# A graph layer's node update on one core: count terms of the gates as bf16 rows on TensorE, sums transposed from their table, loops unrolled

## The chip, the cores and the metric

The kernel runs on one core of a Trainium2 chip. The metric is the device time of one execution in microseconds. A core has TensorE (PE, whose weight loads the profile lists as PEld), VectorE (DVE), ScalarE (ACT), GpSimd (POOL) and SyncE (SP, here an issuer of DMAs); they run in parallel and meet at semaphores.

## What is computed

3125 nodes with 256 features, 50000 edges with 64 features. The reference, cut to what matters:

```python
h = jnp.maximum(_layernorm(x, axis=-1), 0.0)
edge_in = jnp.concatenate([h[row], h[col], edge_attr], axis=-1)
msg = jax.nn.relu(edge_in @ W1.T + b1) @ W2.T + b2
agg = jax.ops.segment_sum(msg, row, num_segments=h.shape[0])
gx = agg @ W_ih.T + b_ih
gh = h @ W_hh.T + b_hh
r = sigmoid(xr + hr); z = sigmoid(xz + hz)      # thirds of gx and gh
n = tanh(xn + r * hn)
return x + (1.0 - z) * n + z * h
```

## The kernel before

Nodes lie in 25 blocks of 128 (`NB`). Edges are sorted by the block of their node into 416 tiles of 128 (`NT`). The order on each engine is written out by hand; only semaphores tie the engines together.

**Start (about 0 to 40 us).** PE counts edges per bin, and folds W2 into W_ih (`fold_weights`, which fills `wc_s`). `fold_bias` (L1089) multiplies b2 into W_ih in the same way, with b2 spread over 128 columns; ACT copies the result to `cb_s` (L962, L963). A chain of small DVE and PE operations then works out where each bin starts.

**Sorting (about 40 to 331 us).** 196 superchunks: DVE compares lane codes, PE gathers rows by a product with that mask (L1169), ACT moves them from PSUM (`move`, L917), POOL scatters them to DRAM (L507, an indirect DMA each). Between them PE makes, for each node block, the transposed h, the products for the messages (`pq`, L1188 and L1190) and the n part of gh (`gn`). Biases enter as products of `ones_r` with `brow`, two fp32r rows that hold the high and the low part of each bias (L1190, L1196, L1212).

**Edge loop (about 338 to 870 us).** For each tile POOL issues one indirect gather (L521) from a table of 16 slots; PE transposes (L1263, L1264), adds the terms (L1272 to L1275), and sums the messages by node (`node_sums`, L1282, fp32); DVE adds the gathered rows (L813) and adds the sums into the table `xs` (L822); ACT copies and applies relu (L1000, L1004). Each row of `xs` has 256 sums and, in column `H`, the count of the node's edges. Among the tiles PE makes the r and z parts of gh, 46 half products of `hidden` (L1210, then L1212 for the bias); 4 more lie ahead of the loop. They go to DRAM (`spill`).

**Node update (about 870 to 963 us).** It begins once all sums are added (`s_added`). For block b:

- ACT copies the sums out of `xs` (L1028, `copy_sums`), PE transposes the copy (L1311), ACT moves the transposed sums to `sT` (L1034).
- PE multiplies them by `wc_s`: 512 columns for r and z (L1321), 256 for n (L1325), and adds the bias of n with `ones_r` and `brow` (L1327). Each fp32 product shows in the profile as two records.
- DVE adds count times `cb_s` to the loaded hidden part (`hidden_part`, L850, 512 columns), adds that to the r and z product (L863), and adds count times `cb_s` to the n product (L865). ACT takes the sigmoid (L1038); DVE multiplies r by hn (L870), adds (L878); ACT takes tanh (L1042).
- POOL subtracts n from h (L529), DVE multiplies by z (L874), POOL adds x and the rest (L534, L537), SP stores (L423) and loads x and hidden parts of later blocks (L375, L379).

DVE's order in a step is L863(b), L865(b), L850(b+1), L870(b), L874(b-1), L878(b). PE's is the transposition of block b+3, then all products of block b+1. The first six steps and the last seven are written out, twelve between them run in a loop (`Fori`) of two turns.

## Time and profile before

| | |
|---|---|
| median of 3 runs | 961.87 us (960.7 to 972.91) |
| the profiled execution's own time | 964.82 us |
| its span in the trace | 963.1 us |
| busy share of the span: PE, DVE, ACT, POOL | 94%, 76%, 54%, 71% |

Idle time in the profile is followed by an arrow to what ended it. In the page, PE's share of busy time includes pipelined matmuls, whose ends are modelled, so a busy PE need not be PE at its peak. The profiled execution lies 2.95 us above the median.

### The profile page before, as it was taken

How to read it: one execution, taken by the hardware profiler on the slowest of the kernel's cores; microseconds unless marked ns; L12 is line 12 of the kernel's file. 1: busy time of each engine (PE TensorE's matmuls, PEld its weight loads, DVE VectorE, ACT ScalarE, POOL GpSimd, SP SyncE). 2: the span in 40 equal slices, each digit the busy share in tenths (PEclk: the TensorE clock that was granted, in tenths of full speed). 3: DMA queues.
4: the chain of work that ended last, by engine and by line, in shares of the span. 5: the costliest groups of instructions: out<-in, count | busy, mean ns of one | idle time of the engine just before them, and what ended most of it. 6: DMA issues, size and time to landing. Idle time of an engine off the chain costs nothing.

```text
span 963.1 us, 22161 instructions
## 1 busy us (share of the span) xinstructions
PE 908.1 (94%) x5687; PEld 723.7 (75%) x5687; DVE 729.4 (76%) x2196; ACT 518.5 (54%) x1365; POOL 688.1 (71%) x719
## 2 busy tenths in 40 slices
PE   5899899997999799999999999999999999998995
PEld 3676676765777578888888888888888888984553
DVE  8899657774677257777777777777777777877998
ACT  1356545663466445565555555555555555654442
POOL 7477666766667677777777777777777777754777
PEclk9589869997799879999999999999999999999998
DMA  9757757765676586666676666666666666773783
GB/s 290 230 181 215 222 173 219 210 214 173 196 219 212 169 253 174 186 182 178 168 245 182 179 176 178 177 174 185 181 176 171 172 176 168 216 81 94 234 238 106
DMA packets 128897, 182.34 MB, mean 189 GB/s; under 512 B 16320, under 2 KB 95232, under 8 KB 128784
## 3 DMA queue, kind: packets, MB, share of 16 engines
q0 software_dynamic: 33216, 90.48, 32.8%
q1 hardware_dynamic: 91072, 86.02, 31.1%
q10 hardware_dynamic: 4496, 4.47, 1.6%
q8 instruction: 56, 0.92, 0.4%
q14 instruction: 57, 0.47, 0.2%
HBM read 120.64 MB, written 60.25 MB: 188 GB/s over the span
## 4 chain that ended last, share of the span: by engine, by line
PE 65%; DVE 11%; DMA 10%; issue 7%; POOL 3%; ACT 2%; DVEq 1%; SPq 0%; POOLq 0%; ACTq 0%
PE bank L1282 16%; DMA sorted_rows<-arena,dest_i 8%; PE bank L1169 7%; PE bank L1272 7%; PE bank L1274 5%; PE bank L1273 4%; PE bank L1275 4%; PE bank L1210 4%; PE bank L1188 4%; PE bank L1263 3%; PE bank L1264 2%; DVE arena L870 2%; POOL sorted_rows L507 2%; PE bank L1212 1%; DVE arena L579 1%
## 5 line engine op out<-in xcount | busy, mean ns | idle before, releaser
L521 POOL DMA_INDIRECT arena<-q_table,didx x416 | 394.9, 949 | 130.2 <-issue 110.9
L507 POOL DMA_INDIRECT sorted_rows<-arena,dest_i x196 | 204.5, 1043 | 93.7 <-issue 39.5
L1004 ACT ACTIVATE arena<-arena 128x256 f32<-128x256 f32 x416 | 173.9, 418 | 180.5 <-DVE arena L813 179.9
L1282 PE MATMUL bank<-arena,arena_r 128*128 128x257 f32 x832 | 247.8, 379 | 2.6 <-ACT arena L1004 2.5
L822 DVE TENSOR_TENSOR xs<-xs,bank 128x257 f32 x416 | 175.6, 422 | 57.9 <-PE bank L1282 21.9
L813 DVE TENSOR_TENSOR arena<-bank,arena 128x256 f32<-128x256 f32 x416 | 173.7, 417 | 60.4 <-PE bank L1275 55.3
L1169 PE MATMUL bank<-arena_r 128*112 128x130 f32 x1176 | 174.5, 297 | 4.3 <-DVE arena_r L665 4.3
L1000 ACT ACTIVATE arena_r<-bank 128x256 fp32r<-128x256 f32 x416 | 153.8, 370 | 42.0 <-PE bank L1264 42.0
L665 DVE TENSOR_SCALAR arena_r<-lane_code,code 128x336 fp32r<-128x336 f32 x392 | 137.8, 399 | 50.8 <-PE bank L1169 49.5
L1169 PEld LDWEIGHTS bank<-arena_r 128*112 128x112 f32 x1176 | 147.0, 196 | 31.0 <-issue 13.8
L917 ACT ACTIVATE arena<-bank 112x390 f32<-112x390 f32 x196 | 96.2, 498 | 133.1 <-PE bank L1169 107.3
L1263 PE MATMUL bank<-ident_r,arena_r 128*128 128x128 f32 x416 | 164.5, 396 | 2.5 <-DVE arena_r L807 2.5
L1272 PE MATMUL bank<-w1c_hi,arena_r 128*128 128x256 f32 x416 | 147.2, 354 | 0.0
L1282 PEld LDWEIGHTS bank<-arena,arena_r 128*128 128x128 f32 x832 | 127.0, 188 | 4.2 <-ACT arena L1004 3.6
L807 DVE TENSOR_SCALAR arena_r<-iota_f,arena_r 128x128 fp32r<-128x128 f32 x416 | 127.5, 308 | 0.0
L1274 PE MATMUL bank<-p_tab,arena_r 128*128 x416 | 117.5, 282 | 0.0
L1273 PE MATMUL bank<-w1c_lo,arena_r 128*128 128x256 f32 x416 | 117.3, 282 | 0.0
L1275 PE MATMUL bank<-p_tab,arena_r 128*128 x416 | 116.8, 281 | 0.0
L1264 PE MATMUL bank<-ident_r,arena_r 128*128 128x128 f32 x416 | 95.6, 230 | 0.0
L1273 PEld LDWEIGHTS bank<-w1c_lo,arena_r 128*128 128x128 f32 x416 | 79.3, 191 | 0.1
L1264 PEld LDWEIGHTS bank<-ident_r,arena_r 128*128 128x128 f32 x416 | 58.8, 141 | 27.2
L1274 PEld LDWEIGHTS bank<-p_tab,arena_r 128*128 128x128 f32 x416 | 78.7, 189 | 0.0
(193 smaller groups left out, 1236.0 us busy)
## 6 DMA issues: line engine op xcount, KB each, us to landing
arena_r<-sorted_rows SPq DMA_DIRECT2D x104, 260.0 KB, 3.3
spill<-room SPq DMA_DIRECT2D x50, 256.0 KB, 3.1
arena<-in_ea SPq DMA_DIRECT2D x24, 512.0 KB, 5.3
arena<-q_table,didx POOLq DMA_INDIRECT x416
room<-spill SPq DMA_DIRECT2D x13, 512.0 KB, 3.9
arena<-spill SPq DMA_DIRECT2D x12, 512.0 KB, 4.0
xs<-in_x ACTq DMA_DIRECT2D x1, 3200.0 KB, 24.8
q_table<-q_tmp SPq DMA_DIRECT2D x25, 128.0 KB
```

What stands on the lines that cost most here:

```text
L507: pool.indirect_dma_start(out=sorted_rows, out_offset=bass.IndirectOffsetOnAxis(ap=dest_i[:, kc, c:c + 1], axis=0), in_=rowout[0:LN, s % 8 ...
L521: pool.indirect_dma_start(out=gath[:, t % NG, :], out_offset=None, in_=q_table, in_offset=bass.IndirectOffsetOnAxis(ap=didx[:, t % SR:t % ...
L813: V.tensor_tensor(pre[:, t % 4, :], ps_pre[t % 3][:, 0:H], gath[:, t % NG, :], ALU.add).then_inc(pre_ready, 1)
L822: V.tensor_tensor(s, s, ps_seg[t % 2][:, 0:SW], ALU.add).then_inc(s_added, 1)
L1004: A.activation(m_t[:, t % 4, 0:H], pre[:, t % 4, :], ACT.Relu).then_inc(m_ready, 1)
L1169: last = T.matmul(ps_sort[s % 4][0:LN, g * ROW:(g + 1) * ROW], picks[:, (2 * s + i) % (2 * PR), g * LN:(g + 1) * LN], rows[:, kc % 2, t % ...
L1263: T.transpose(bk[:, 0:P].bitcast(F32R), srt[:, g, at:at + P], ident_r[:, :])
L1264: T.transpose(bk[:, P:2 * P].bitcast(F32R), oh[:, t % 8, :], ident_r[:, :]).then_inc(tr_psum, 1)
L1272: T.matmul(acc, tT[:, t % 4, 0:P], w1c_hi[:, :], start=True, stop=False)
L1273: T.matmul(acc, tT[:, t % 4, 0:P], w1c_lo[:, :], start=False, stop=False)
L1274: T.matmul(acc, tT[:, t % 4, P:2 * P], p_tab[:, bass.ds(off, H)], start=False, stop=False)
L1282: T.matmul(ps_seg[t % 2][:, 0:SW], oh[:, t % 8, :].bitcast(F32), m_t[:, t % 4, :], start=True, stop=True).then_inc(seg_psum, 1)
```

## The change

The gates' biases, and the product of the counts with the folded b2, become one product on TensorE: weights `counts[:, b, :]`, 9 rows of bf16, and columns `gate_rows`, 9 rows of bf16. Rows 0 to 2 and 3 to 5 of `counts` are the high and the low part of the count, rows 6 to 8 are ones; `gate_rows` holds the three bf16 parts of W_ih·b2 twice, in rows 0 to 2 and 3 to 5, and those of the summed biases in rows 6 to 8. `rest` adds it to both accumulations of each block, so DVE has L850 and L865 no more, PE has no bias product in `hidden` (L1212) and none at L1327. The sums are transposed straight from `xs`; the counts are transposed once, cut into high and low part by ACT and DVE, and moved into their rows by six DMAs on SP at the head of the update. Nine DMAs move `gate_rows`, in SP's queue in the sorting. `fold_bias` becomes `edge_gates`: 12 products of one column. ACT fills `counts` with ones (9 partitions by 3200) in the sorting. The loops of the update are written out.

```diff
+            def move_gates():
+                sp.wait_ge(gates_cut, 3)
+                for row in range(9):
+                    sp.dma_start(gate_rows[row:row + 1, :].rearrange("a (p c) -> a p c", p=P),
+                                 gate_cut[:, row // 6, row % 3, :]).then_inc(gates_moved, 16)
...
+                if s == 5 * 2 * J:
+                    move_gates()
...
+            sp.wait_ge(ones_set, 1)
+            for row in range(6):
+                if row % 3 == 0:
+                    sp.wait_ge(count_lo_made if row else count_hi_made, 1)
+                sp.dma_start(counts[row:row + 1, :, :], (count_lo if row >= 3 else count_hi)[:, :]).then_inc(counts_moved, 16)
...
+            def gates():
+                dve.wait_ge(edge_gates_psum, 1)
+                link(V.tensor_copy(gates_s[:, 0, :], bank[0][:, 0:G3 // P]))
+                V.tensor_copy(gate_cut[:, :, 0, :], gates_s[:, :, :]).then_inc(gates_cut, 1)
+                for i in range(2):
+                    dve.wait_ge(gates_cut, i + 1)
+                    link(V.tensor_tensor(gate_rest[:, :, :], gate_rest[:, :, :] if i else gates_s[:, :, :],
+                                         gate_cut[:, :, i, :], ALU.subtract))
+                    V.tensor_copy(gate_cut[:, :, i + 1, :], gate_rest[:, :, :]).then_inc(gates_cut, 1)
...
+            dve.wait_ge(count_hi_made, 1)
+            V.tensor_tensor(count_lo[:, :], bank[7][0:NB, H:H + P], count_hi[:, :], ALU.subtract).then_inc(count_lo_made, 1)
...
+            for b in range(NB):
+                gate_sum(b)
+                if b >= 1:
+                    gated(b - 1)
+                new_sum(b)
+            gated(NB - 1)
...
-            act.wait_ge(wc_psum, 3)
-            A.activation(cb_s[:, 0:512], bank[0][:, :], ACT.Copy)
-            A.activation(cb_s[:, 512:G3], bank[5][:, 0:256], ACT.Copy).then_inc(wc_ready, 1)
...
+                    if kc == 6 and c == 4:
+                        A.activation(counts[:, :, :], ones[0:9, 0:1].unsqueeze(2).to_broadcast([9, NB, P]), ACT.Copy
+                                     ).then_inc(ones_set, 1)
...
+            act.wait_ge(counts_psum, 1)
+            A.activation(count_hi[:, :], bank[7][0:NB, H:H + P], ACT.Copy).then_inc(count_hi_made, 1)
...
-                for lo, n, one in ((0, 512, bank[0]), (512, 256, bank[5])):
+                for m in range(G3 // P):
                     for c in range(2):
-                        last = T.matmul(one[:, 0:n], b2_s[:, c:c + 1].to_broadcast([P, P]), wih_s[:, c, lo:lo + n],
+                        last = T.matmul(bank[0][:, m:m + 1], wih_s[:, c, m::G3 // P], b2_s[:, c:c + 1],
                                         start=(c == 0), stop=(c == 1))
...
-                T.matmul(one[:, 0:H], h_T, whh_s[:, c, lo:lo + H], start=(c == 0), stop=False)
+                last = T.matmul(one[:, 0:H], h_T, whh_s[:, c, lo:lo + H], start=(c == 0), stop=(c == 1))
                 if c == 1:
-                    T.matmul(one[:, 0:H], ones_r[:, :], brow[:, H + lo:2 * H + lo], start=False, stop=True
-                             ).then_inc(gh_psum, 1)
+                    last.then_inc(gh_psum, 1)
...
+            T.transpose(bank[7][0:NB, H:H + P], xs_b[:, :, H], ident[:, :]).then_inc(counts_psum, 1)
...
+            def rest(b, one, lo, n):
+
+                T.matmul(one[:, 0:n], counts[:, b, :], gate_rows[:, lo:lo + n], start=False, stop=True
+                         ).then_inc(gx_psum if lo else rz_psum, 1)
+
+            for b in range(3):
+                sums_T(b)
+            products(0)
+            pe.wait_ge(gates_moved, 9 * 16)
+            pe.wait_ge(counts_moved, 6 * 16)
+            rest(0, ps_rz[0], 0, 512)
+            rest(0, ps_n[0], 512, 256)
+            for b in range(1, NB):
+                if b + 2 < NB:
+                    sums_T(b + 2)
+                products(b)
```

TensorE at the head of the node update, before: products of block 0, transpositions of blocks 2 and 3, products of block 1.

```order
L1321 MATMUL bank2<-wc_s,arena 128x512 [waits sT_ready]
L1321 MATMUL bank2<-wc_s,arena 128x512
L1325 MATMUL bank5<-wc_s,arena 128x256 x2
L1327 MATMUL bank5<-brow,ones_r 128x256
L1311 MATMUL bank0<-ident,arena 128x128 [waits sT_ready,s_copied]
L1311 MATMUL bank0<-ident,arena 128x128
L1311 MATMUL bank1<-ident,arena 128x128 [waits sT_ready,s_copied]
L1311 MATMUL bank1<-ident,arena 128x128
L1321 MATMUL bank3<-wc_s,arena 128x512 [waits sT_ready]
L1321 MATMUL bank3<-wc_s,arena 128x512
L1325 MATMUL bank6<-wc_s,arena 128x256 x2
L1327 MATMUL bank6<-brow,ones_r 128x256
```

The same place in the changed kernel; ahead of it stand the transposition of the counts (L1292) and those of the sums of blocks 0 to 2.

```order
L1310 MATMUL bank2<-wc_s,arena 128x512 [waits sT_ready]
L1310 MATMUL bank2<-wc_s,arena 128x512
L1310 MATMUL bank5<-wc_s,arena 128x256 x2
L1316 MATMUL bank2<-gate_rows,counts 128x512 [waits counts_moved,gates_moved]
L1316 MATMUL bank5<-gate_rows,counts 128x256
L1298 MATMUL bank1<-ident,xs 128x128 [waits sT_ready]
L1298 MATMUL bank1<-ident,xs 128x128
L1310 MATMUL bank3<-wc_s,arena 128x512 [waits sT_ready]
L1310 MATMUL bank3<-wc_s,arena 128x512
L1316 MATMUL bank3<-gate_rows,counts 128x512
L1310 MATMUL bank6<-wc_s,arena 128x256 x2
L1316 MATMUL bank6<-gate_rows,counts 128x256
```

A block has two products from `counts` where it had one from `ones_r`: one follows the 512 columns, one the 256. Only block 0 has both at its end, behind a wait for the DMAs, and the transpositions of block 3 and all of block 1 are queued behind that wait.

The SP queue at the head of the node update in the changed kernel, behind the loads of the first three hidden parts.

```order
L397 DMA room<-spill 128x1024 x2
L448 DMA counts<-count_hi 1x25x128 [waits count_hi_made,ones_set]
L448 DMA counts<-count_hi 1x25x128 x2
L448 DMA counts<-count_lo 1x25x128 [waits count_lo_made]
L448 DMA counts<-count_lo 1x25x128 x2
L397 DMA room<-spill 128x1024 [waits hn_ready] x2
```

Before, the third of the loads was followed at once by the next hidden part, whose wait is for POOL's L529; now six transfers of 25 pieces of 256 bytes each lie between them.

## Rows read from the trace of the kernel before

**Rows 1.** Page, part 4: shares of the chain that ended last, by engine.

```profile
PE 65%; DVE 11%; DMA 10%; issue 7%; POOL 3%; ACT 2%; DVEq 1%; SPq 0%; POOLq 0%; ACTq 0%
```

**Rows 2.** Windows: us, busy us of PE, PEld, DVE, ACT, POOL; clock, DMA.

```profile
225.00:249.00 24.00, 18.76 (x73) 13.58 (x73) 11.08 (x30) 8.89 (x20) 14.71 (x16) 0.55 0.54 168
345.00:870.00 525.00, 521.32 (x3543) 454.68 (x3541) 406.27 (x1340) 303.77 (x874) 389.23 (x411) 1.00 0.65 178
```

**Rows 3.** Source L521 (min, median, max ns; first and last start us).

```profile
L521 POOL DMA_INDIRECT arena<-q_table,didx x416: 942/947/1017, 337.8 to 858.2; - x139
```

**Rows 4.** Timeline of POOL: start us, us, operation, idle before it.

```profile
839.45 0.95 POOL L521 DMA_INDIRECT arena<-q_table,didx  x1 [0.30 <-DVE arena L813]
```

**Rows 5.** Chain in order of time, end of the edge loop: start us, us, what.

```profile
858.24 8.58 DMA arena<-q_table,didx
...
870.07 0.42 ACT arena L1028
...
871.51 1.98 PE bank L1321 x4
```

**Rows 6.** Chain in order of time, a half product of `hidden` and the next tile.

```profile
648.30 0.31 PE bank L1212
648.61 0.21 PE bank L1263
...
649.88 0.06 PE bank L1263
```

**Rows 7.** Timeline of PE, one block of the update.

```profile
881.34 0.44 PE L1311 MATMUL bank<-ident,arena 128*128 128x128 f32 x2
881.61 1.88 PE L1321 MATMUL bank<-wc_s,arena 128*128 128x512 f32 x4
883.33 1.03 PE L1325 MATMUL bank<-wc_s,arena 128*128 128x256 f32 x4
884.29 0.38 PE L1327 MATMUL bank<-brow,ones_r 2*128 2x256 f32 x1
884.60 0.44 PE L1311 MATMUL bank<-ident,arena 128*128 128x128 f32 x2
```

**Rows 8.** Timeline of PE in the sorting: bf16 products of 49 rows, and neighbours.

```profile
290.94 0.28 PE L1138 MATMUL bank<-arena,ones_b 128*128 128x128 bf16 x2
291.15 0.39 PE L1144 MATMUL bank<-group_start_T,three_b 49*128 49x256 bf16 x2
291.46 0.81 PE L1169 MATMUL bank<-arena_r 128*112 128x130 f32 x6
```

**Rows 9.** Timeline of DVE, L863 of block 1 and of block 24.

```profile
877.11 0.68 DVE L863 TENSOR_TENSOR arena<-bank,room 128x512 f32<-128x512 f32 x1
...
954.78 0.68 DVE L863 TENSOR_TENSOR arena<-bank,room 128x512 f32<-128x512 f32 x1
```

**Rows 10.** Groups of DVE by line and form, 877 to 955 us: busy us, mean ns.

```profile
L870 DVE TENSOR_TENSOR arena<-arena 128x256 f32<-128x256 f32 x12 | 11.4, 946 | 0.0
L850 DVE SCALAR_TENSOR_TENSOR arena<-cb_s,xs,arena 128x512 f32<-128x512 f32 x12 | 10.8, 896 | 0.0
```

**Rows 11.** DMA issues: times, KB each, median us from issue to landing.

```profile
brow<-bias_cut SPq DMA_DIRECT2D x2, 5.0 KB, 3.4
```

**Rows 12.** Timeline of SP: one issue in the update.

```profile
892.56 0.43 SPq L423 DMA_DIRECT2D out<-arena  x1
```

**Rows 13.** Timeline of the start, all engines.

```profile
19.43 4.45 PE L1093 MATMUL bank<-arena,b_s 128*128 128x512 f32 x8
...
22.28 1.06 ACT L910 ACTIVATE arena_r<-arena 128x1024 fp32r<-128x1024 f32 x1
...
23.67 0.20 DVE L615 TENSOR_REDUCE extent<-reach 128x1 f32<-128x49 f32 x1
23.92 0.30 PEld L1111 LDWEIGHTS bank<-extent,q_tmp 128*128 128x128 f32 x2
```

**Rows 14.** Source L507 (min, median, max ns; first and last start us).

```profile
L507 POOL DMA_INDIRECT sorted_rows<-arena,dest_i x196: 936/945/2039, 39.8 to 330.8; - x196
```

More of the change, by code:

```diff
@@ L537, in finish @@
                 pool.tensor_tensor(o_t[:, r, :], o_t[:, r, :], upd[:, r, :], ALU.add).then_inc(o_ready, 1)
-            def update_step(turn, j):
-                b = turn * UB + j
-                stored = turn * (16 * UB // 3) + 16 * (j // 3)
-                finish(b, j, None if isinstance(stored, int) and stored == 0 else stored, stored + 16)
-            for j in range(UB):
-                update_step(0, j)
-            with pool.Fori(1, NB // UB - 1) as turn:
-                for j in range(UB):
-                    update_step(turn, j)
-            for j in range(UB + 1):
-                update_step(NB // UB - 1, j)
+            for b in range(NB):
+                finish(b, b % UB)
         @block.vector
@@ L765, in _ @@
                             variances(batch_a)
+                        if c == 7:
+                            gates()
                     for b, at in blocks_at(s):
@@ L891, in _ @@
+            for b in range(NB):
+                gate_sum(b)
+                if b >= 1:
+                    gated(b - 1)
+                new_sum(b)
+            gated(NB - 1)
         @block.scalar
@@ L1053, in _ @@
-            for b in range(2):
-                copy_sums(b, b)
-            for b in range(3):
-                sums_T(b, b)
-                copy_sums(b + 2, b + 2)
-            for j in range(UB):
-                update_step(0, j)
-            with act.Fori(1, NB // UB - 1) as turn:
-                for j in range(UB):
-                    update_step(turn, j)
-            for j in range(UB + 1):
-                update_step(NB // UB - 1, j)
+                A.activation(nn[:, b % 3, :], nn[:, b % 3, :], ACT.Tanh).then_inc(n_ready, 1)
@@ L1068, in _ @@
+            for b in range(3):
+                sums_T(b)
+            for b in range(NB):
+                sigmoid(b)
+                if b + 3 < NB:
+                    sums_T(b + 3)
+                tanh(b)
         @block.tensor
@@ L1104, in _ @@
                     fold_weights(1)
-            fold_bias()
+            edge_gates()
             pe.wait_ge(consts_ready, 1)
@@ L1195, in gn @@
                 if c == 1:
[L1196 removed]
+                    T.matmul(acc, ones_r[:, :], brow[:, H:2 * H], start=False, stop=True).then_inc(gn_psum, 1)
             def hidden(b, part, c):
@@ L1313, in sums_T, with products @@
                 last.then_inc(sT_psum, 1)
-            def products(b, j):
+            def products(b):
+                r = b % 3
                 pe.wait_ge(sT_ready, b + 1)
-                if not is_int(b, 3):
-                    pe.wait_ge(gx_read, b - 2)
-                r = j % 3
-                for c in range(2):
-                    last = T.matmul(ps_rz[r][:, :], sT[:, r, c * P:(c + 1) * P], wc_s[:, c, 0:512],
-                                    start=(c == 0), stop=(c == 1))
-                last.then_inc(rz_psum, 1)
-                for c in range(2):
-                    T.matmul(ps_n[r][:, 0:H], sT[:, r, c * P:(c + 1) * P], wc_s[:, c, 512:G3],
-                             start=(c == 0), stop=False)
-                T.matmul(ps_n[r][:, 0:H], ones_r[:, :], brow[:, 4 * H:5 * H], start=False, stop=True).then_inc(gx_psum, 1)
@@ L1329, in update_step @@
-            def update_step(turn, j):
-                b = turn * UB + j
-                if not (isinstance(b, int) and b + 3 >= NB):
-                    sums_T(b + 3, j + 3)
-                if not (isinstance(b, int) and b + 1 >= NB):
-                    products(b + 1, j + 1)
-            for b in range(2):
-                sums_T(b, b)
-            products(0, 0)
-            sums_T(2, 2)
-            for j in range(UB):
-                update_step(0, j)
-            with pe.Fori(1, NB // UB - 1) as turn:
-                for j in range(UB):
-                    update_step(turn, j)
@@ L1345, in _ @@
-            for j in range(UB + 1):
-                update_step(NB // UB - 1, j)
+                if b >= 3:
+                    pe.wait_ge(n_sum, b - 2)
+                if b == 2:
+                    pe.wait_ge(count_lo_made, 1)
+                for one, lo, n in ((ps_rz[r], 0, 512), (ps_n[r], 512, 256)):
+                    for c in range(2):
+                        T.matmul(one[:, 0:n], sT[:, r, c * P:(c + 1) * P], wc_s[:, c, lo:lo + n], start=(c == 0), stop=False)
+                    if b > 0:
+                        rest(b, one, lo, n)
```

173 lines of the change are left out of this document (69 added, 104 removed).

## The prediction, made before the changed kernel ran

> **What bounds the kernel now.** I read the page first. Its chain that ended last gives PE 65% [rows 1], and the windows show PE busy for 521.32 of the 525 us of the edge loop [rows 2]. That reads as a TensorE bound, and the change takes 46 bias products out of this loop. So the next view was the one line that feeds it, POOL's gather L521: 416 issues, the first at 337.8, the last at 858.2 [rows 3]. That is 520.4 / 415 = 1.254 us from start to start. The timeline shows 0.95 of work and 0.30 between [rows 4]; 1.25, which is the same as the mean over the whole loop. POOL therefore never waited longer than its own gap of 0.30, even where the row names DVE as releaser. The chain at the end confirms it: the last gather, issued at 858.24, takes 8.58 to land, and a few steps behind it the node update begins at 870.07 [rows 5]. PE only keeps pace.
>
> The node update runs from 870.07 to the end of the span, 963.1. Its cycle on DVE is (954.78 − 877.11) / 23 = 3.377 us, the starts of L863 of block 1 and of block 24 [rows 9]. PE's own cycle is 884.60 − 881.34 = 3.26 [rows 7]: 0.27 from the transpositions to L1321, 1.72 for its four records, 0.96 to L1327, 0.31 to the next block. So DVE sets the pace there, by only 0.12 us. No step of the mean is left over for the loop's branches; writing the loops out is worth 0.
>
> **The change, part by part.**
>
> *Bias products of the edge loop (L1212).* One takes 0.31 on PE's chain, and the next tile's L1263 takes 0.21 where it takes 0.06 without it [rows 6]: 0.46 each, 21.2 us for 46. All of it lies beside POOL's issues, which don't change and wait for nothing that PE sets. I cost it at 0; were the gathers no cover, it would be a gain of 21.2.
>
> *DVE in the update.* L850 (0.90) and L865 go; L850 alone takes DVE's cycle from 3.377 to at most 2.5 [rows 9, 10]. L870 stands at 0.95 [rows 10]. DVE stops being the bound. What is next is PE, at 3.26 if nothing changed there. `gated(b-1)` now stands ahead of L870(b) and waits for POOL's subtraction; it has PE's whole cycle for that, and POOL's three operations wait behind it. I add nothing.
>
> *PE in the update.* L1327 goes; two products of 9 rows in bf16 come, 512 and 256 columns. No row has 9 rows; two bounds stand near. Below, the bf16 products of 49 rows in the sorting [rows 8]: two of 128 columns before them need 0.21 to the next start, the two of 256 need 0.31, so 256 more columns cost 0.10, about one column a cycle at 2.4 GHz, and 0.10 is left over at each side of the visit to 49 rows. Above, L1327 with 2 rows in fp32r [rows 7]: its 256 columns stream in 0.11 but 0.31 pass, 0.20 behind it; ahead of it 0.96 − 0.86 = 0.10 (L1325's four records at half of the 0.43 of L1321's); and the transpositions take 0.27 for two streams of 0.11, 0.06 more. A visit costs 0.36 besides its stream by L1327, and 0.10 + 0.10 + 0.06 = 0.26 by the 49 rows. The new ones are bf16, so I take 0.26. Cycle: 1.72 + 0.86 + 0.21 for what stays, 0.21 + 0.11 for the new streams, 2 × 0.26: 3.63. With 0.36 it is 3.83, with nothing besides the streams 3.11. At 3.63 PE is the bound, and 23 cycles less two transpositions of 0.21 (the last blocks have none) make 83.1 against 77.7: **+5.4**.
>
> The rows show a halt at each change of row count, ahead of and behind it [rows 7, 8]. The Trainium skill's TensorEngine Tiling (Array Packing), Key Properties, says that changing the tiling mode, not just the tile, drains TensorE; by that rule, on which the trace agrees (0.10 at each side), this change doubles the drains of a block from two to four and speaks against itself, at 3.63 or more; without it the cycle would be 3.11.
>
> *Head of the update.* Before, 870.07 to 871.51 pass from the first copy to L1321 [rows 5]. Now the transposition of the counts and ACT's copy of them take the place of the copies of sums; I take them as equal. Block 0's fp32 passes end at 871.5 + 2.58 = 874.1. The high part of the counts is ready about half of those 1.44 us in, 870.8. SP issues six DMAs at 0.43 [rows 12]; the last begins at 870.8 + 5 × 0.43 = 872.95. The nearest landing is that of `brow`, also to one partition: 3.4 [rows 11], so 876.35. PE waits 2.2 us there, and all products of block 1 are queued behind it. Then both rests (0.32 of stream, 0.2 of halts): 876.9. Transpositions 0.27, passes 1.72, rest 0.31, and some 0.3 to DVE give 879.5 for block 1's L863, where it was 877.11: **+2.4**. Bounds: +0.3 if the six land before PE gets there (only block 1's rest is added), +6 if each issue takes 0.9.
>
> *Drain.* From the last L863 to the end pass 963.1 − 954.78 = 8.3 us. L865 and the other block's L874 no longer stand between its steps: **−0.5**, bounds 0 and −0.95, a whole L870.
>
> *Ahead of the edge loop.* `fold_bias` took 4.45 and ended just ahead of L1111 at 23.92, which waited for DVE's L615, done at 23.87 [rows 13]. `edge_gates` has 24 loads for 24 records; at the 0.15 of L1111's two it takes 3.6, at half clock 7.2: 0 to +2.7, I take 0.3. ACT's fill of 3200 elements: L910 has 1.06 for 1024 [rows 13], so at most 3.3 in ACT's queue, with the moves of the sorting, and so POOL's scatters, behind it. POOL scatters every (330.8 − 39.8) / 195 = 1.49 [rows 14] where its issue alone would allow about 1.25, and eight buffers lie between ACT and it; 0 to +3.3, I take 0.5. SP's nine DMAs, 9 × 0.43 = 3.9, delay the stores and the load of edges behind them, whose users lie several superchunks on: 0 to +3.9, I take 0.2. The work of `gates()` on DVE is small and lies beside a wait for ACT. Together **+1.0**.
>
> **Sum.** 5.4 + 2.4 − 0.5 + 1.0 = +8.3. The profiled execution, span 963.1 and own time 964.82, would become 971.4 and 973.1. It lies 2.95 above the median, so the median goes from 961.87 to 970.2.
>
> **The rivals.**
>
> *A, products of few rows cost only their stream.* PE's cycle is 3.11 and DVE's lower, so the update gains: 23 × 3.11 − 0.4 = 71.1, −6.6, and with the other terms −3.7: 958.2. For it: the halts may belong to fp32r. Against: the 49 rows are bf16 and halt too. The skill's TensorE: Matmul & The Clock Gate, "Why this matters for your kernels", has a single product of 32 rows take the time of one of 128, which is this case.
>
> *B, the edge loop was PE's.* Then the 21.2 us come off: 949.0. For it: PE's 65% and 521 of 525 us. Against: 415 issues without one wait.
>
> *C, slower by over 2%: the clock.* From 225 to 249 us the granted clock was 0.55 of full, with PE busy for only 18.76 of 24 us [rows 2]. If the wait for the counts, right behind the sparse end of the edge loop, brings such a stretch (1.2 GHz) into the update, where PE is now the bound, it costs 0.45 × 24 = 10.8: 981.0. It decides from a stretch of 24 us on. Against: the clock held through the same sparse end before, 1.00 over the whole loop [rows 2].
>
> *D, the sorting pays in full.* ACT's fill or SP's nine DMAs add 3 to 4 more: 974.
>
> **How the numbers follow.** Forecast 0.60, its own range 966 to 975 (halts of 0.2 to 0.36); A 0.14; B 0.05; C 0.08; D 0.13. The range leaves out B, C and a part of A: 959 to 977. What a measurement of this kernel can tell from no change is about 2%, that is below 942.6 or above 981.1. None of A, B, D or the forecast passes it; only half of C does, and mishaps together: faster 0.01, same 0.94, slower 0.05.
>
> **What would show it.** L521 still at 1.254 from start to start and last issued 520 us behind the first; PE now with gaps in the edge loop. In the update a cycle near 3.63 on PE, with DVE waiting for the product of the counts; a wait for the counts' DMAs of about 2 us at its head. If L521 waits, or the loop gets shorter, the reading of the bound is wrong; a cycle of 3.2 or less makes A right; an update as long as before makes the price of the halts wrong.

## The result, and the profile after

| | kernel before | changed kernel |
|---|---|---|
| median (us) | 961.29 (960.22 to 972.91, 4 executions) | 980.96 (977.53 to 991.32, 4 executions) |
| ratio | | 1.0253, 95% interval 1.0183 to 1.0323 |
| profiled execution: time, span | 964.82, 963.1 | 977.53, 975.8 |
| first and last scatter | 39.8, 330.8 | 41.3, 336.0 |
| first and last gather | 337.8, 858.2 | 342.9, 862.5 |
| last gather to the end | 104.9 | 113.3 |

Slower by 2 to 2.5%, outside the range. (The tables' ratios leave the slowest executions of each kernel out, the medians don't.) The two profiled spans differ by 12.7 us: +1.5 up to the first scatter, +3.7 in the sorting, −0.1 up to the first gather, −0.8 in the edge loop and +8.4 in the update.

The two source views of the changed kernel, its scatter (L522) and its gather (L536); the columns are as in [rows 3], below them what ended POOL's idle time ahead of them:

```profile
L522 POOL DMA_INDIRECT sorted_rows<-arena,dest_i x196: 936/942/1969, 41.3 to 336.0; - x196
```

```profile
L536 POOL DMA_INDIRECT arena<-q_table,didx x416: 942/946/1017, 342.9 to 862.5; - x139
  issue: 114.8, 377
  DVE arena L828: 11.0, 36
```

The gathers take 519.6 us, against 520.4 in [rows 3]: 1.252 us a tile. The windows show what PE did meanwhile, and what it does in the update (columns as in [rows 2]):

```profile
345.00:870.00 525.00, 509.93 (x3507) 456.03 (x3508) 406.62 (x1344) 301.38 (x877) 392.31 (x415) 0.99 0.65 181
881.00:967.00 86.00, 86.00 (x279) 39.81 (x278) 54.10 (x95) 33.36 (x70) 51.03 (x69) 1.00 0.62 184
```

In the edge loop PE has 11 us less to do and the loop ends when it did. In the update PE has not one gap in 86 us. The page's chain has changed its shares accordingly; beside PE 65% in [rows 1]:

```profile
PE 48%; POOL 16%; DMA 13%; issue 12%; DVE 6%; ACT 4%; DVEq 1%; SPq 1%; POOLq 0%; ACTq 0%
```

The loop keeps its pace; where PE has gaps, the chain now runs over POOL. PE's timeline for one block of the update, against [rows 7]:

```profile
899.35 0.44 PE L1298 MATMUL bank<-ident,xs 128*128 128x128 f32 x2
899.63 1.88 PE L1310 MATMUL bank<-wc_s,arena 128*128 128x512 f32 x4
901.44 0.38 PE L1316 MATMUL bank<-gate_rows,counts 9*128 9x512 bf16 x1
901.76 1.13 PE L1310 MATMUL bank<-wc_s,arena 128*128 128x256 f32 x4
902.82 0.28 PE L1316 MATMUL bank<-gate_rows,counts 9*128 9x256 bf16 x1
903.03 0.44 PE L1298 MATMUL bank<-ident,xs 128*128 128x128 f32 x2
```

The cycle is 903.03 − 899.35 = 3.68 us. The four wide records take 1.81 to the next start where 1.72 stood. The 9-row products take 0.32 for 512 columns and 0.21 for 256, each 0.10 more than the columns alone. The narrow records, with a 9-row product on either side, take 1.06, which is 0.20 over half of 1.72. VectorE now waits for that product in every block (source view of L869, first and last starts, and what ended its idle time):

```profile
L869 DVE TENSOR_TENSOR arena<-bank,room x13: 692/692/693, 881.0 to 967.8; 128x512 f32<-128x512 f32 x13
  PE bank L1316: 30.6, 25
```

The chain in order of time at the head of the update (start us, us, what), where [rows 5] ended:

```profile
873.48 0.44 DVE xs L837
873.91 0.04 issue
873.96 0.43 PE bank L1292
...
874.47 0.28 ACT count_hi L1028
874.78 0.04 issue
874.82 0.83 SPq L448
...
877.86 0.66 SPq L448
```

One window holds the stretch in which PE transposes the counts and begins on block 0's products. Its granted clock is 0.50, the lower of the two levels (1.2 GHz):

```profile
871.70:878.50 6.80, 5.89 (x14) 3.05 (x14) 1.27 (x4) 1.42 (x4) 0.00 (x0) 0.50 0.02 3
```

The timeline of PE shows what that comes to, and the start of the kernel, where L1079 stands in place of the 4.45 us of L1093 in [rows 13]:

```profile
880.55 0.48 PE L1316 MATMUL bank<-gate_rows,counts 9*128 9x512 bf16 x2 [0.66 <-DMA counts<-count_lo]
```

```profile
19.26 5.48 PE L1079 MATMUL bank<-b_s,arena 128*128 128x1 f32 x24
24.60 0.65 PE L1094 MATMUL bank<-groups,before_bin 128*128 128x49 f32 x2
25.05 0.55 PE L1097 MATMUL bank<-extent,q_tmp 128*128 128x1 f32 x2
```

L1097 starts at 25.05, L1111 stood at 23.92: +1.1 here, +1.5 at the first scatter. The clock fell to half in the middle of L1079, at 21.8. Its weight loads in the half ahead of that (the first line), and all 24 in e7, further down, which ran at half clock throughout:

```profile
L1079 PEld LDWEIGHTS bank<-b_s,arena x12: 297/317/317, 19.2 to 21.7; 128*128 128x128 f32 x12
L1079 PEld LDWEIGHTS bank<-b_s,arena x24: 316/317/333, 25.9 to 31.1; 128*128 128x128 f32 x24
```

The median load takes 317 ns in both, so the clock is not what sizes these products.

One stretch of the sorting stands out. Windows of the changed kernel, and then of the kernel before, at the same place (the stretch begins some 2 us into the first window and ends some 2 us into the second):

```profile
118.70:156.20 37.50, 36.62 (x141) 27.16 (x143) 16.81 (x46) 15.23 (x35) 18.38 (x20) 0.53 0.52 159
156.20:193.70 37.50, 35.32 (x229) 25.96 (x231) 26.61 (x75) 22.30 (x50) 25.60 (x25) 0.97 0.64 199
```

```profile
118.70:156.20 37.50, 36.69 (x202) 27.17 (x201) 23.60 (x65) 19.55 (x44) 25.14 (x25) 0.78 0.62 198
156.20:193.70 37.50, 35.64 (x239) 26.01 (x238) 28.36 (x82) 23.40 (x54) 26.83 (x26) 1.00 0.71 210
```

PE is as busy in all four (35.3 to 36.7 of 37.5 us), but at a granted clock of 0.53 (half, 1.2 GHz) it finishes 141 records where it finishes 229 at 0.97. The sorting depends on PE, so it depends on the clock.

### The profile page after: what moved, and what is told of

It is laid out like the page before. It is cut to its first block, busy times and chain, and to the rows that moved or that the text cites. A ratio compares the mean times of both kernels' runs of the same rounds, so it can differ in the third digit from the quotient of the medians.

```text
span 975.8 us, 21870 instructions
## 1 busy us (share of the span) xinstructions
PE 914.6 (94%) x5656; PEld 731.6 (75%) x5679; DVE 704.9 (72%) x2153; ACT 512.0 (52%) x1340; POOL 677.8 (69%) x719
## 4 chain that ended last, share of the span: by engine, by line
PE 48%; POOL 16%; DMA 13%; issue 12%; DVE 6%; ACT 4%; DVEq 1%; SPq 1%; POOLq 0%; ACTq 0%
POOL arena L536 16%; PE bank L1155 10%; DMA arena<-q_table,didx 8%; PE bank L1310 7%; PE bank L1268 6%; PE bank L1174 5%; DMA sorted_rows<-arena,dest_i 4%; PE bank L1258 3%; PE bank L1180 2%; PE bank L1196 2%; PE bank L1259 2%; PE bank L1261 2%; PE bank L1260 2%; DVE arena L828 2%; DVE arena L582 1%
## 5 line engine op out<-in xcount | busy, mean ns | idle before, releaser
L536 POOL DMA_INDIRECT arena<-q_table,didx x416 | 394.1, 947 | 130.2 <-issue 114.8
L522 POOL DMA_INDIRECT sorted_rows<-arena,dest_i x196 | 204.9, 1045 | 96.8 <-issue 35.9
L1268 PE MATMUL bank<-arena,arena_r 128*128 128x257 f32 x832 | 252.9, 385 | 14.4 <-ACT arena L1006 14.1
L1155 PE MATMUL bank<-arena_r 128*112 128x130 f32 x1176 | 180.2, 303 | 2.7 <-DVE arena_r L668 2.6
L1155 PEld LDWEIGHTS bank<-arena_r 128*112 128x112 f32 x1176 | 151.9, 202 | 30.1 <-issue 15.4
L1249 PE MATMUL bank<-ident_r,arena_r 128*128 128x128 f32 x416 | 170.5, 410 | 3.3 <-DVE arena_r L822 3.3
L1250 PE MATMUL bank<-ident_r,arena_r 128*128 128x128 f32 x416 | 95.1, 229 | 0.0
```

The lines of the kernel that those rows point to most:

```text
L522: pool.indirect_dma_start(out=sorted_rows, out_offset=bass.IndirectOffsetOnAxis(ap=dest_i[:, kc, c:c + 1], axis=0), in_=rowout[0:LN, s % 8 ...
L536: pool.indirect_dma_start(out=gath[:, t % NG, :], out_offset=None, in_=q_table, in_offset=bass.IndirectOffsetOnAxis(ap=didx[:, t % SR:t % ...
L1155: last = T.matmul(ps_sort[s % 4][0:LN, g * ROW:(g + 1) * ROW], picks[:, (2 * s + i) % (2 * PR), g * LN:(g + 1) * LN], rows[:, kc % 2, t % ...
L1249: T.transpose(bk[:, 0:P].bitcast(F32R), srt[:, g, at:at + P], ident_r[:, :])
L1250: T.transpose(bk[:, P:2 * P].bitcast(F32R), oh[:, t % 8, :], ident_r[:, :]).then_inc(tr_psum, 1)
L1268: T.matmul(ps_seg[t % 2][:, 0:SW], oh[:, t % 8, :].bitcast(F32), m_t[:, t % 4, :], start=True, stop=True).then_inc(seg_psum, 1)
```

## The experiments

Two questions: is the update's loss what the few-row products cost, and where do the other microseconds come from, which the forecast did not have? The first theory for the second was that ACT's fill of ones (L979, 2.85 us at 115.0, just ahead of that stretch) starves PE and so brings the half clock.

**e1: the fill behind the sorting.**

```diff
-                    if kc == 6 and c == 4:
-                        A.activation(counts[:, :, :], ones[0:9, 0:1].unsqueeze(2).to_broadcast([9, NB, P]), ACT.Copy
-                                     ).then_inc(ones_set, 1)
...
+            A.activation(counts[:, :, :], ones[0:9, 0:1].unsqueeze(2).to_broadcast([9, NB, P]), ACT.Copy
+                         ).then_inc(ones_set, 1)
```

> The changed kernel with one edit: ACT's fill of counts stands behind the sorting instead of at its superchunk 52. Theory (the fill starves TensorE, whose clock then falls and the sorting loses some 12 us, of which 5 to 6 stay): the last scatter goes back from 336 us to about 331, no half-clock stretch of 37 us from 119 on, and the time falls by 5 to 15 us to 966 to 972. Rival (start, the nine DMAs, or chance of the clock): no change, 977 to 985.

Measured: median 975.24, ratio 1.0141 (0.9985 to 1.0296). In its profile the last scatter started at 335.3, and a half-clock stretch of 58 us began at 83.9. Moving the fill removed neither.

**e2: the kernel before with such a fill at the same place.**

```diff
+                    if kc == 6 and c == 4:
+                        for i in range(3):
+                            if i:
+                                act.wait_ge(filled, i)
+                            A.activation(scratch[:, :], ones[0:9, 0:1].to_broadcast([9, 1067]), ACT.Copy).then_inc(filled, 1)
```

> The kernel before with a fill of the same length (three of 1067 elements on 9 partitions into a scratch tile) at the same place of ACT's queue. Theory: 5 to 15 us slower than before, 966 to 975, with a half-clock stretch from near 120 us. Rival: within 3 us of before.

Measured: ratio 1.0007 (0.9932 to 1.0083); last scatter 328.2. The fill ends at 112.7 us; behind it come 3.4 us at half clock (from 114.8), not 37, and the clock is 1.00 from 118.2 to 150. The theory of the fill fell with these two.

**e3: the kernel before without its bias products in the edge loop.** It leaves the biases of r and z out of its output.

```diff
-                    T.matmul(one[:, 0:H], ones_r[:, :], brow[:, H + lo:2 * H + lo], start=False, stop=True
-                             ).then_inc(gh_psum, 1)
+                    last.then_inc(gh_psum, 1)
```

> The kernel before without the bias product of the r and z parts of gh (L1212), so these biases are missing from its output. Theory (POOL's gathers set the edge loop): within 3 us of before, gathers still 1.254 us apart. Rival (TensorE sets it): 15 to 21 us faster, 940 to 947.

Measured: ratio 1.0064 (0.9997 to 1.013). Its gathers:

```profile
L521 POOL DMA_INDIRECT arena<-q_table,didx x416: 942/946/1013, 330.0 to 849.4; - x139
```

519.4 us without the products. With them it is 520.4 in the kernel before, 521.0 in e2 and 519.3 in e12, so they cost nothing that can be seen: the loop is POOL's.

**e4 and e14: all 128 rows.** `counts` and `gate_rows` get 128 partitions, the unused rows of `gate_rows` are zero, and ACT's fill of ones covers all 128; nothing else changes.

```diff
-        gate_rows = sb("gate_rows", [9, G3], BF16)
+        gate_rows = sb("gate_rows", [P, G3], BF16)
-        counts = sb("counts", [9, NB, P], BF16)
+        counts = sb("counts", [P, NB, P], BF16)
...
+                link(V.memset(gate_rows[:, :], 0.0))
```

> The changed kernel with counts and gate_rows on all 128 rows (ones times zero in rows 9 to 127), so that the added products no longer change the row count of TensorE. Theory (a change of row count costs 0.26 to 0.28 a visit): TensorE's cycle in the update falls from 3.68 to 3.15 to 3.25 us and the update by some 10 us. Rival (the second product costs by itself): cycle stays at 3.6 or more. The sorting is left as it is in the changed kernel.

> The 128-row variant of the changed kernel once more (the same start, transfers and fill as the changed kernel; only the number of rows in the last products differs, in the update). Its ten executions had a median of 107 us of half clock. Theory L: 105 to 125 us again, ratio 0.995 to 1.000, and the time lies about 13 us under the changed kernel's at the same half clock. Theory P: the excess shows here too, since nothing ahead of the update differs: 130 us or more, ratio 1.005 to 1.012.

Measured: e4 ratio 1.0002 (0.9945 to 1.006), e14 0.9975 (0.992 to 1.0031), half clock 107 and 115 us. PE in the update of e4:

```profile
904.85 1.88 PE L1311 MATMUL bank<-wc_s,arena 128*128 128x512 f32 x4
906.57 0.38 PE L1317 MATMUL bank<-gate_rows,counts 128*128 128x512 bf16 x1
906.78 1.03 PE L1311 MATMUL bank<-wc_s,arena 128*128 128x256 f32 x4
907.65 0.27 PE L1317 MATMUL bank<-gate_rows,counts 128*128 128x256 bf16 x1
907.76 0.38 PE L1299 MATMUL bank<-ident,xs 128*128 128x128 f32 x2
907.98 1.88 PE L1311 MATMUL bank<-wc_s,arena 128*128 128x512 f32 x4
```

From each start to the next pass 1.72, 0.21, 0.87, 0.11 and 0.22 us: 3.13 a block, against 3.68. The halts are gone, with fourteen times the rows: 1.81 is 1.72 again, 0.32 is 0.21, 1.06 is 0.87, 0.21 is 0.11 and the transpositions' 0.28 is 0.22. From the last gather to the end 99.9 us (e14: 100.2), 13 less than the changed kernel's 113.3.

The Trainium skill (TensorEngine Tiling (Array Packing), Key Properties) has a change of the tiling mode drain TensorE; the trace agrees in that about 0.10 us is lost ahead of and behind each 9-row product and not here. That a change of row count is such a change of mode is my reading; no run shows it. The Trainium skill's TensorE: Matmul & The Clock Gate, "Why this matters for your kernels", has a single product of 32 rows take the time of one of 128. The trace agrees for the records themselves (0.38 us for 512 columns, of nine rows and of 128), but not from start to start: 0.11 us for 256 columns of 128 rows, 0.21 for nine.

**e6: one visit to nine rows a block in place of two.**

```diff
-                    if b > 0:
-                        rest(b, one, lo, n)
+                if b > 0:
+                    rest(b, ps_rz[r], 0, 512)
+                    rest(b, ps_n[r], 512, 256)
```

> Both 9-row products of a block stand behind its four 128-row products, so the row count changes twice a block in place of four times. Theory H (each change of the row count halts TensorE for about 0.10 us): cycle in the update 3.68 - 0.20 = 3.48 us, gate sum of block 0 to block 24 about 83.5 us. Rival W (the rest of the cycle is the few-row products' own length and the change costs nothing): the cycle stays 3.6 to 3.7 us, 86 to 88 us. Rival D (VectorE, whose wait for the 512-column sum now ends later, becomes the bound): over 88 us.

```profile
910.65 0.44 PE L1298 MATMUL bank<-ident,xs 128*128 128x128 f32 x2
910.93 2.75 PE L1310 MATMUL bank<-wc_s,arena 128*128 128x512 f32 x8
913.61 0.49 PE L1317 MATMUL bank<-gate_rows,counts 9*128 9x512 bf16 x2
914.03 0.44 PE L1298 MATMUL bank<-ident,xs 128*128 128x128 f32 x2
```

The cycle is 914.03 − 910.65 = 3.38 us, against 3.68 with two visits and 3.13 with none (e4). The first visit to nine rows costs 0.25 and the second 0.30, so theory H, a little above its 0.20; VectorE's later wait did not become the bound. From block 0's gate sum to block 24's pass 86.8 us with two visits (881.0 to 967.8, and 86.8 again in e5, e13 and e16), 80.8 with one (890.4 to 971.2), 73.8 with none (889.1 to 962.9, and 73.8 again in e14). (Its one time, 980.56, says little, for its last scatter came at 345.3.)

**e5, e13, e16: the changed kernel again.** These are the runs on the second question.

> The changed kernel, unaltered, beside the kernel before in five rounds. Theory U (the change costs what its own places show: first scatter +1.5 us, last gather to the end 113.3 against 104.9 us, so about +10 us; where the sorting ends is chance, set by where the stretches at the lower granted clock fall): ratio 1.010 and between 1.004 and 1.016, and in the profile the last gather to the end again 112 to 114 us. Theory S (the change also lengthens the sorting in every execution, +3.7 us or more, and more besides): ratio 1.020 to 1.030, and the last scatter again near 336 us.

> The changed kernel, unaltered, once more. So far its ten executions had 121 to 198 us of half clock (twice the span by one minus the mean granted clock), median 139; sixty-four of the kernel before had 66 to 176, median 110. Theory L (that excess is largely chance, and the change itself costs what its own places show, about 8 us): this time a median of 105 to 120 us of half clock, some executions at 965 to 970 us, and a ratio of 1.005 to 1.012. Theory P (the changed kernel always has some 25 us more of half clock, each worth about 0.4 us): again a median of 130 us or more and a ratio of 1.018 to 1.027.

> The changed kernel, unaltered. In three sets of executions its half clock (twice the span by one minus the mean granted clock) had medians of 137, 141 and 116 us, the kernel before 100 to 118 in its sets. Theory L (the excess is mostly chance): median within 15 us of the kernel before's beside it, ratio 1.005 to 1.012. Theory P (some 25 us more belongs to the change): over 20 us more, ratio 1.015 or more.

| set | changed: median us, half clock | before: median us, half clock | ratio |
|---|---|---|---|
| e5 | 986.28, 141 | 962.32, 100 | 1.021 (1.0134 to 1.0287) |
| e13 | 973.51, 116 | 967.18, 110 | 1.0093 (1.004 to 1.0145) |
| e16 | 984.19, 133 | 967.66, 113 | 1.0133 (1.0015 to 1.0252) |

Half clock is the time that an execution spent at the lower level, reckoned as 2 × (1 − mean granted clock) × span; the table has the median over a set's executions. e5 went by theory S in its ratio, though its update (113.6 us) is theory U's; e13 went by L; e16 fell between (20 us more, 1.0133). The profiled executions of this one kernel show where the spread sits. Sources of the scatter in e5, e13 and e16:

```profile
L522 POOL DMA_INDIRECT sorted_rows<-arena,dest_i x196: 936/942/1901, 41.2 to 344.2; - x196
```

```profile
L522 POOL DMA_INDIRECT sorted_rows<-arena,dest_i x196: 936/942/2291, 41.3 to 333.7; - x196
```

```profile
L522 POOL DMA_INDIRECT sorted_rows<-arena,dest_i x196: 936/942/3112, 41.4 to 323.9; - x196
```

and the windows of e5 and e16 over their sorting (e5's ends with its first gather):

```profile
41.20:351.30 310.10, 293.75 (x1676) 219.26 (x1675) 206.40 (x615) 168.48 (x375) 200.72 (x197) 0.83 0.62 193
```

```profile
41.00:324.00 283.00, 264.96 (x1670) 197.54 (x1669) 205.03 (x614) 166.20 (x372) 200.74 (x196) 0.92 0.67 208
```

The same instructions take 303 us from first to last scatter at a clock of 0.83, 282 at 0.92. The start (41.2 to 41.4) and the update (113.3 to 113.6 from the last gather) stay put, and the gathers take 519.2 to 519.6 us. All of it is in the sorting.

Taken together, I put a line through span against half clock. The kernel before (114 executions): 922.5 + 0.381 × half clock, residues (the scatter about the line) 2.0 us. The changed kernel (28): 925.6 + 0.419 × half clock, residues 2.7. At 120 us of half clock, the lines give 968.3 and 975.9: **+7.6 us at equal half clock**. (The line of e4 and e14, 22 executions, 916.4 + 0.382 × half clock, gives 962.2, 6.1 under the kernel before. That of e3, 10 executions, gives 965.1, 3.2 under it: far from rival B's 21.2, and where these 3 us lie no run shows.) Means of half clock are 115.2 ± 2.5 (standard error) and 132.5 ± 6.0, 17 us more, which at 0.4 us each is +7. The two make the 14.7 us by which the means of the spans differ, 1.5%. A line is an adjustment and no experiment. What supports it is that e4's and e14's distance to the changed kernel by the lines, 13.7 us, is the 13.1 to 13.4 that their updates differ by in the profiles.

**e7 and e9: the 24 column products of the folded bias behind the placing of the tiles**

```diff
-            edge_gates()
             pe.wait_ge(consts_ready, 1)
...
             T.matmul(bank[4][:, 0:1], before_bin[:, :], tiles_f[:, :], start=True, stop=True).then_inc(tile_psum, 1)
+            edge_gates()
```

> The 24 one-column products of the folded bias (5.48 us in the changed kernel) are issued behind the product that places the tiles in place of behind the counting of bins. Theory E (they delay the first scatter because TensorE is on the path at their old place, and not at the new one, where it waits for VectorE): first scatter at 39.4 to 39.9 us as in the kernel before. Rival F (any place ahead of the first scatter costs as much, since VectorE's answer to TensorE's next product waits there too): first scatter 41 us or later, up to 43.

> The changed kernel with the 24 column products behind the placing of the tiles, timed (one execution of it so far: 965.42 us, clock 0.952). What is in question is why the changed kernel's ten executions had a mean granted clock of 0.902 to 0.938, while forty of the kernel before had 0.912 to 0.965, half of them 0.944 or more. Theory P (the column products right behind the counting of bins shift where TensorE's half-clock stretches begin, from 24.1 to 19.8 us, and so more of the sorting falls to half clock): mean clock back to a median of 0.94 or more, and although the first scatter is 3 us later than in the changed kernel the ratio to before is 1.008 to 1.018. Rival Q (the nine transfers and the fill inside the sorting do it): mean clock stays at 0.93, ratio 1.02 to 1.03.

Measured: first scatter at 44.4 in both, so rival F, and beyond its 43: 3 us worse than at their own place. e9's ratio is 1.0107 (1.0059 to 1.0154), its mean clock 0.946, that of the kernel before beside it 0.946; both figures are theory P's. (The stretches that its expectation puts at 24.1 and 19.8 us begin at 26.1 and 21.8 in the profiles' windows.) PE's timeline of e7 shows the wait that the change had filled, and that the new place had none so long:

```profile
23.12 0.63 PE L1093 MATMUL bank<-groups,before_bin 128*128 128x49 f32 x2 [3.74 <-DVE groups L612]
...
26.01 5.46 PE L1079 MATMUL bank<-b_s,arena 128*128 128x1 f32 x24
31.40 0.49 PE L1105 MATMUL bank<-clear_from,quarter 25*100 25x1 f32 x2
```

**e10, e11, e12: which part brings more half clock?** e10 puts the four wide products back at the start (its folded bias of the gates is then wrong), e11 has the nine transfers (`move_gates()`) and the fill behind the sorting, e12 is the kernel before with the column products in addition. The edits of e10 and of e12:

```diff
-                for m in range(G3 // P):
+                for lo, n, one in ((0, 512, bank[0]), (512, 256, bank[5])):
                     for c in range(2):
-                        last = T.matmul(bank[0][:, m:m + 1], wih_s[:, c, m::G3 // P], b2_s[:, c:c + 1],
+                        last = T.matmul(one[:, 0:n], b2_s[:, c:c + 1].to_broadcast([P, P]), wih_s[:, c, lo:lo + n],
                                         start=(c == 0), stop=(c == 1))
```

```diff
+                for m in range(G3 // P):
+                    for c in range(2):
+                        last = T.matmul(bank[5][:, 256 + m:257 + m], wih_s[:, c, m::G3 // P], b2_s[:, c:c + 1],
+                                        start=(c == 0), stop=(c == 1))
```

> The changed kernel with the 24 column products replaced by the four wide products that the kernel before had at this place (the folded bias of the gates is then wrong, its six columns are taken from a wide product; all later work is the changed kernel's). Theory P: TensorE's start is the kernel before's, so the first scatter returns to 39.4 to 39.9 us, the first long half-clock stretch begins at 24 us in place of 19.8, the mean clock returns to a median of 0.94, and the ratio to before is 1.007 to 1.012 (the update alone). Rival Q: first scatter also 39.4 to 39.9 us, but mean clock 0.93 and ratio 1.018 or more.

> The changed kernel with the nine small transfers and the fill of ones both behind the sorting; the column products stay at their place. Theory P: no better than the changed kernel, mean clock median 0.93, ratio 1.018 to 1.028. Rival Q: mean clock 0.94 or more, ratio 1.008 to 1.013.

> The kernel before with the 24 column products in addition, behind its four wide ones; nothing reads their result. Theory P, if what matters is that the column products stand there: mean clock falls to a median of 0.93 and the ratio to before is 1.012 or more, of which 5 us (0.5%) are the later first scatter (44 to 45 us). Rival Q: mean clock 0.94 as before, ratio 1.003 to 1.007. If what matters is only at what time the first half-clock stretch begins, it begins here at 24 us as in the kernel before, and the result is rival Q's.

| run | ratio | mean clock, median | before's |
|---|---|---|---|
| e9 | 1.0107 | 0.946 | 0.946 |
| e10 | 1.0067 (1.0024 to 1.0111) | 0.941 | 0.946 |
| e11 | 1.0117 (1.0045 to 1.0188) | 0.937 | 0.946 |
| e12 | 1.0118 (1.0056 to 1.0179) | 0.937 | 0.946 |

e10's first scatter is back at 39.5, so the column products do cost the start. For the clock the table points to them (0.937 twice with them at their place, 0.946 and 0.941 without), but e11's ratio is rival Q's, and e4 and e14 have them there too, and the changed kernel's whole sorting, with 117.1 ± 5.6 us of half clock in 22 executions. Theory P is not shown, and the runs don't settle it.

**e8, e15, e17: the repairs together.** 128 rows; the nine transfers and the fill behind the sorting; three of the six transfers of the counts issued by POOL. e8 also moves the column products as e7 does; e15 leaves them at their place; e17 leaves four columns there and moves two.

```diff
-            for row in range(6):
-                ...
+            for row in range(3):
+                sp.dma_start(counts[row:row + 1, :, :], count_hi[:, :]).then_inc(counts_moved, 16)
...
+            for row in range(3, 6):
+                pool.dma_start(counts[row:row + 1, :, :], count_lo[:, :]).then_inc(low_moved, 16)
```

> All the repairs together: 128-row operands for the last products (the unused rows of one are zero), the 24 products of the folded bias behind the placing of the tiles, the nine small transfers and the fill of ones behind the sorting, and the six transfers of the counts on two queues (SP's and POOL's, three each). Theory U with the places' prices: against the kernel before, start 0, update 105 down to 98.5 us from the last gather to the end (full rows 99.9 in their own run, and up to 1.5 us for the second queue): ratio 0.994, 0.989 to 0.999. Rival G (POOL's queue issues so slowly that the second queue gives nothing, 0 or a loss of 1 us): ratio 0.995 to 0.998, last gather to the end 100 us or more. Rival S (something of the change lengthens the sorting wherever its parts stand): ratio 1.005 or more.

> All the repairs, but the 24 column products at the changed kernel's own place (their later place cost 3 us at the first scatter): first scatter 41.3 us, last gather to the end 99.9 us, so against the kernel before start +1.5 and update -5.0. Theory L: ratio 0.994 to 0.998. Theory P: over 1.003.

> The kernel of e15 with the folded bias cut in two: four of its six columns (16 records, 3.65 us at the 0.228 us that each took) stay behind the counting of bins, where TensorE without them waited 3.74 us for VectorE; the last two (1.8 us) go behind the placing of the tiles, where it waited 1.2 us. Theory G (each part is hidden as far as that wait reaches): first scatter at 39.8 to 40.5 us in place of 41.3 to 41.8, and a ratio 0.001 lower than e15's, 0.990 to 0.995. Rival F (the later part delays VectorE's chain in full): first scatter 41 us or later.

| run | first scatter | last gather to the end | median us (before's) | ratio |
|---|---|---|---|---|
| e8 | 44.7 | 99.9 | 963.47 (962.32) | 0.9989 (0.9951 to 1.0026) |
| e15 | 41.8 | 99.2 | 956.61 (967.18) | 0.9933 (0.988 to 0.9985) |
| e17 | 41.2 | 99.8 | 963.58 (967.66) | 0.9923 (0.9867 to 0.9978) |

e15 and e17 beat both kernels, by 0.7% and 0.8% against the one before, and neither interval reaches 1. Their lines lie 7.4 and 8.5 us under that of the kernel before at 120 us of half clock. POOL's three issues take 1.63 us together, and block 0's last products no longer wait in e8. Splitting the column products let PE keep its dates up to `tiles_f` (25.59 in e17's timeline, 25.56 in e7's), but the first scatter came at 41.2, not at 40, as rival F had it.

## Why the prediction missed

**The bound of the edge loop: right.** 1.252 us from gather to gather in the changed kernel, 519.4 us with the biases gone from the kernel before as well (e3). The 46 products were worth nothing in the loop, and rival B is out.

**The halts of few-row products: right, slightly low.** 3.63 forecast, 3.68 measured. I had 0.26 a visit from the 49-row bf16 products; e4 and e6 give 0.25 and 0.30. Over the 23 steps from block 1's gate sum (883.48) to block 24's (967.75) it comes to 84.3 us where 83.1 was forecast: +6.6 against 77.7, and not +5.4. The two starts stand in VectorE's timeline of the changed kernel:

```profile
883.48 0.69 DVE L869 TENSOR_TENSOR arena<-bank,room 128x512 f32<-128x512 f32 x1 [0.18 <-PE bank L1316]
...
967.75 0.69 DVE L869 TENSOR_TENSOR arena<-bank,room 128x512 f32<-128x512 f32 x1 [1.12 <-PE bank L1316]
```

That rival A loses is shown by e4: with 128 rows the cycle is 3.1, which is the cycle that A wanted for nine. Few rows are dearer than many here. VectorE stopped being the bound, as said.

**The head: right in kind, its date by luck.** PE waited for the counts' transfers, but for 0.66 us, not 2.2. SP's six issues took longer than forecast (0.66 to 0.83 us each where I took 0.43 from another shape), and the landing took 1.9, not 3.4. The two errors cancel: the counts were there 17.9 us behind the last gather, where 18.1 was forecast. The wait was shorter because block 0's passes lasted until 879.9 in place of 2.6 us from their start at 875.76. The stretch at half clock from 871.7 to 878.5 lay on them: 4.13 us for eight records that take 2.75 at full clock (e6). e2, e3 and e12 have such a 6.8 us stretch there too and need 106.1, 106.5 and 107.2 us from the last gather to the end. The one profile of before had none there (104.9); its own lies behind 954.8, when PE has nothing left to do. So of the update's +8.4 some 2 us are the luck of that profile, and against kernels with the same stretch the change costs about 113.3 − 106.6 = 6.7 there, where 7.3 was forecast (5.4 + 2.4 − 0.5). With the cycle's +6.6 and a drain of 8.05 us in place of 8.3, that leaves some 0.4 for the head, where the profile without the stretch gives +2.1.

**The start: low.** The first scatter comes 1.5 us later where 0.3 was taken for `edge_gates` from a span of 0 to 2.7. Its 24 records took 0.228 us each. The forecast had 0.15 from L1111's loads and 0.30 at half clock; but these loads take 317 ns at either level, where L1111's take 188 at full clock and L1097's 333 at half. The loads of L1079 read every sixth column of `wih_s`, those of L1111 adjacent ones; that this sets their time is likely and not shown. The term is mis-sized by 1.2 us.

**The sum: near at equal clock, and wrong as a time.** +8.3 was forecast, and the two lines differ by +7.6 us at 120 us of half clock. That is in part luck, since the cycle's term and the start's were each 1.2 us too low, and the head's, against kernels with the same stretch, was 2 us too high. The step that failed is the sum's silent one: the sorting was carried over from the profiled execution as if it took the same 291 us each time, and the range held only mishaps of the new operations (0 to +3.9 for each). The sorting of one and the same kernel takes 282 to 303 us (e16, e5), by the stretches at half clock that fall into it. [Rows 2] showed one, 0.55 over 24 us, and rival C asked for such a stretch in the update alone, not in the stage where the row stands. That its 981.0 is the measured 980.96 is luck: the stretch in the update was 6.8 us long, not 24, and cost some 2 us, not 10.8. The kernel before ranges from 950.23 to 992.68 in one set of 25 executions; a range of 959 to 977, built on a median of three, was too narrow by that alone. Four executions with a median of 137 us of half clock against a mean of 115 for the kernel before is 22 × 0.4 = 9 us, and 7.6 + 9 is near the 19.7 between the medians. The rest can be the kernel before's own median, 961.29 there and 962.32 to 969.59 in the later sets.

**What stays open.** Whether the changed kernel's 17 ± 6.5 us more of half clock belong to it. For it: 28 executions against 114. Against it: e4 and e14 have the same work up to the end of the edge loop and show 117 us, as the kernel before does. The sets ran on several chips, and most of the excess is in one of them: on that of e5 and e8 the means are 153 and 133 against 108 for the kernel before, on that of e13 120 against 115, on that of e16 131 against 118. The chip is a rival that no run here separates. The fill is not its cause (e1, e2); nor are the fill and the nine transfers shown to be (e11).

## What to carry to other kernels

Price a product by what it does to its neighbours: padding the rows of a 9-row operand with zeros to 128 made it 0.25 to 0.30 us a visit cheaper, and by itself turned a change that loses 7.6 us at equal half clock into one that wins 6.1. (The ratios of e4 and e14, 1.0002 and 0.9975, don't tell it from no change; e15 and e17 are clear of 1.) Where a stage depends on PE and the clock has half stretches in it, take the spread of the kernel's own executions into the range, and compare kernels by span at equal mean clock before looking for a cause in the change. A wait that the profile shows (3.74 us at the start, in e7) is room for about that much work: 5.48 us put there delay the next product by 1.5 (24.60 against 23.12).

## What was not expected of the hardware

- Each microsecond at half clock costs 0.38 to 0.42 us of the whole span, where 0.5 would be all that PE loses in it. What catches up the rest is not shown.
- 24 products of one column took 5.48 us with half of them at full clock and 5.46 at half clock throughout (e7); their weight loads took 317 ns at either level.
- The clock's stretches move from execution to execution of the same instructions: the mean clock went from 0.912 to 0.965 in one set of the kernel before.
- Transfers from 25 partitions into one cost SP 0.66 to 0.83 us each to issue, an output store of 128 partitions 0.43 [rows 12]; POOL issued three in 1.63 us.
